# The second router's logits taken from the attention's normalised columns and from eight gate columns of the output projection

### What is the reference?

```python
def ffn(h):                                     # h: layernorm(x), 4096 rows of 256
    logits = h @ gate_w.T                       # 8 experts
    rw, sel = sigmoid(max(logits)), argmax(logits)
    for e in range(8):
        xs = h * (rw * (sel == e))[:, None]
        out += (xs @ w_up[e].T * silu(xs @ w_gate[e].T)) @ w_down[e].T
x = x + 0.5 * ffn(layernorm(x))
x = x + attention(layernorm(x))                 # latent keys and values, softmax over 1024, 8 heads, then @ Wo.T
x = x + 0.5 * ffn(layernorm(x))
```

### What was edited?

The new row is its old value plus the projected attention, and the old value is its deviation (sigma, kept in st[:, 3]) times the normalised row plus a constant that gate_c cancels. So the logits are sigma times the product of the normalised columns xn_t with gate_c, plus the attention's columns times w_vo times gate_c. The first part is made in batch b itself, four tiles at a time at the end of pairs 0 and 1. For the second, w_vo gets eight more columns, w_vo times gate_c, made once in batch 0 at the end of pairs 2 and 3; the projection is 264 columns wide and VectorE adds the last eight to the logits. Turning, copying and gating the new rows, in the loop and after the last batch, is dropped. The diff, cut to its core:

```diff
 QUERY_BLOCKS = (3, 4)
-LAST_PAIRS = ((0, 7), (1, 0), (1, 7), (2, 0))
-BACK_BLOCK = (2, 3)
+GATE_PAIRS = 2
+GATED_ROWS = 4
 ROUTE_PAIR = PAIRS - 1
...
             link(nc.vector.tensor_tensor(inv, inv, diff, ALU.mult))
+            if tag == "att":
+                nc.vector.tensor_tensor(st[:, 3, t0:t1], var, inv, ALU.mult)
             nc.vector.scalar_tensor_tensor(shift, total, -0.5, inv, ALU.mult, ALU.mult) \
...
-        def pe_pair_turn(pe, n):
-            for c in range(DC):
-                for j in range(2):
-                    t = 2 * n + j
-                    x = x_res[:, ds(t * XS + c * P, P)] if not isinstance(t, int) else x_all[:, t, c * P:(c + 1) * P]
-                    last = nc.tensor.transpose(ps_x[:, (2 * c + j) * P:(2 * c + j + 1) * P], x, ident[:, :])
-            last.then_inc(sem("pair_turned"), 1)
-        def act_pair_cols(act, n, i):
-            act.wait_ge(sem("pair_turned"), n + 1)
-            nc.scalar.activation(x_col[:, i % 2, :], ps_x[:, :], ACT.Copy).then_inc(sem("pair_copied"), 1)
-        def pe_pair_logits(pe, n, i):
-            rows = slice(QUAD * i, QUAD * (i + 1))
-            pe.wait_ge(sem("pair_copied"), n + 1)
-            for c in range(DC):
-                last = nc.tensor.matmul(ps_x[rows, 0:2 * P], gate_c[:, c, :], x_col[:, i % 2, 2 * c * P:2 * (c + 1) * P],
-                                        start=(c == 0), stop=(c == DC - 1))
-            last.then_inc(sem("pair_logits"), 1)
-        def dve_pair_keep(dve, n, i):
-            rows = slice(QUAD * i, QUAD * (i + 1))
-            dve.wait_ge(sem("pair_logits"), n + 1)
-            nc.vector.tensor_copy(logit_q[rows, :], ps_x[rows, 0:2 * P]).then_inc(sem("pair_kept"), 1)
-        def pe_back(pe, m, kept):
-            pe.wait_ge(sem("pair_kept"), kept)
+        def pe_row_logits(pe, b, p):
+            for j in range(GATED_ROWS):
+                t = QT * b + GATED_ROWS * p + j
+                for c in range(DC):
+                    last = nc.tensor.matmul(ps_x[:, j * EXPERTS:(j + 1) * EXPERTS], xn_t[:, c, t * P:(t + 1) * P],
+                                            gate_c[:, c, 0:EXPERTS], start=(c == 0), stop=(c == DC - 1))
+            last.then_inc(sem("row_logits"), 1)
+        def dve_row_logits(dve, b, p):
+            dve.wait_ge(sem("row_logits"), GATE_PAIRS * b + p + 1)
+            t0 = QT * b + GATED_ROWS * p
+            to = logits[:, t0 * EXPERTS:(t0 + GATED_ROWS) * EXPERTS].rearrange("p (t e) -> p t e", e=EXPERTS)
+            sigma = st[:, 3, t0:t0 + GATED_ROWS].unsqueeze(2).to_broadcast([P, GATED_ROWS, EXPERTS])
+            nc.vector.tensor_tensor(to, ps_x[:, 0:GATED_ROWS * EXPERTS].rearrange("p (t e) -> p t e", e=EXPERTS),
+                                    sigma, ALU.mult).then_inc(sem("row_logits_kept"), 1)
+        def pe_turn_vo(pe, i):
             for j in range(2):
-                last = nc.tensor.transpose(back_bank(m)[:, j * P:(j + 1) * P], logit_q[:, j * P:(j + 1) * P], ident[:, :])
-            last.then_inc(sem("back_turned"), 1)
-        def dve_back(dve, m):
-            dve.wait_ge(sem("back_turned"), m + 1)
-            to = logits[:, m * QT * EXPERTS:(m + 1) * QT * EXPERTS]
-            nc.vector.tensor_copy(to.rearrange("p (i j e) -> p i j e", i=PAIRS, j=2),
-                                  back_bank(m).rearrange("p (j i w) -> p j i w", j=2, w=QUAD)[:, :, :, 0:EXPERTS]
-                                  .rearrange("p j i w -> p i j w")).then_inc(sem("logits_back"), 1)
+                for c in range(DC):
+                    last = nc.tensor.transpose(ps_x[:, (2 * j + c) * P:(2 * j + c + 1) * P],
+                                               w_vo[:, 2 * i + j, c * P:(c + 1) * P], ident[:, :])
+            last.then_inc(sem("vo_turned"), 1)
+        def act_vo_columns(act, i):
+            act.wait_ge(sem("vo_turned"), i + 1)
+            nc.scalar.activation(row_pairs[:, i, :], ps_x[:, :], ACT.Copy).then_inc(sem("vo_columns"), 1)
+        def pe_gate_vo(pe, i):
+            pe.wait_ge(sem("vo_columns"), i + 1)
+            for j in range(2):
+                for c in range(DC):
+                    last = nc.tensor.matmul(ps_x[:, j * EXPERTS:(j + 1) * EXPERTS],
+                                            row_pairs[:, i, (2 * j + c) * P:(2 * j + c + 1) * P],
+                                            gate_c[:, c, 0:EXPERTS], start=(c == 0), stop=(c == DC - 1))
+            last.then_inc(sem("vo_gated"), 1)
+        def act_gate_vo(act, i):
+            act.wait_ge(sem("vo_gated"), i + 1)
+            nc.scalar.activation(w_vo[:, 2 * i:2 * i + 2, D:D + EXPERTS],
+                                 ps_x[:, 0:2 * EXPERTS].rearrange("p (j e) -> p j e", e=EXPERTS),
+                                 ACT.Copy).then_inc(sem("vo_kept"), 1)
...
                                  ACT.Copy).then_inc(sem("fold_copied"), 1)
-            nc.scalar.activation(w_vo[:, p, :], FOLDED[:, D:2 * D], ACT.Copy).then_inc(sem("fold_copied"), 1)
+            nc.scalar.activation(w_vo[:, p, 0:D], FOLDED[:, D:2 * D], ACT.Copy).then_inc(sem("fold_copied"), 1)
...
-                def logits_kept():
-                    if made[0]:
-                        pe.wait_ge(sem("pair_kept"), PAIRS * (b - 1) + made[0])
+                def logits_kept(p, d):
+                    if (p, d) > (0, BLOCKS - 1):
+                        pe.wait_ge(sem("row_logits_kept"), GATE_PAIRS * b + min(p if d < BLOCKS else p + 1, GATE_PAIRS))
+                    if first_batch and (p, d) > (GATE_PAIRS, BLOCKS - 1):
+                        pe.wait_ge(sem("vo_kept"), p - GATE_PAIRS)
...
                         pe_shift(pe, 2 * g + 1, 1)
-                    i = pair_at(p, d)
-                    if i is not None:
-                        if d == BLOCKS - 1:
-                            shift_copied(2 * g + 2)
-                        logits_kept()
-                        pe_pair_turn(pe, PAIRS * (b - 1) + i)
+                    if d == BLOCKS - 1 and (p < GATE_PAIRS or first_batch):
+                        shift_copied(2 * g + 2)
+                        if p < GATE_PAIRS:
+                            pe_row_logits(pe, b, p)
+                        else:
+                            pe_turn_vo(pe, p - GATE_PAIRS)
...
                     g = PAIRS * b + p
-                    if pair_at(p, d) is not None:
-                        pe_pair_logits(pe, PAIRS * (b - 1) + pair_at(p, d), pair_at(p, d))
-                        made[0] = pair_at(p, d) + 1
-                    if last_batch and (p, d) == BACK_BLOCK:
-                        shift_copied(2 * g + 1)
-                        pe_back(pe, b - 1, PAIRS * b)
+                    if d == BLOCKS - 1 and first_batch and p >= GATE_PAIRS:
+                        pe_gate_vo(pe, p - GATE_PAIRS)
                     if last_batch and (p, d) == (ROUTE_PAIR, 3):
...
                             shift_copied(2 * g)
-                            logits_kept()
+                            logits_kept(p, d)
                         if p == 0:
...
                     for p in range(PAIRS):
-                        last = nc.tensor.matmul(ps_m[t % 2][:, 0:D], att_o[:, p, t * P:(t + 1) * P], w_vo[:, p, :],
+                        last = nc.tensor.matmul(ps_m[t % 2][:, 0:D + EXPERTS], att_o[:, p, t * P:(t + 1) * P], w_vo[:, p, :],
                                                 start=(p == 0), stop=(p == PAIRS - 1))
                     last.then_inc(sem("projected"), 1)
-                def late_turn(i):
-                    pe.wait_ge(sem("att_added"), QT * b + 2 * i + 2)
-                    bank = ps_s[i // 2][:, i % 2, :]
-                    for c in range(DC):
-                        for j in range(2):
-                            x = x_all[:, b * QT + 2 * i + j, c * P:(c + 1) * P]
-                            last = nc.tensor.transpose(bank[:, (2 * c + j) * P:(2 * c + j + 1) * P], x, ident[:, :])
-                    last.then_inc(sem("late_turned"), 1)
                 if last_batch:
...
                 for t in range(QT):
-                    if t == 0 and not first_batch and not last_batch:
-                        shift_copied(2 * PAIRS * (b + 1))
-                        pe_back(pe, b - 1, PAIRS * b)
+                    if t == 0 and first_batch:
+                        pe.wait_ge(sem("vo_kept"), PAIRS // 2)
                     if t == 2:
-                        if not first_batch and not last_batch:
-                            pe.wait_ge(sem("logits_back"), b)
-                        elif not last_batch:
+                        if not last_batch:
                             shift_copied(2 * PAIRS * (b + 1))
...
                     project(t)
-                    if last_batch and t in (3, 5, 7):
-                        late_turn((t - 3) // 2)
                 pe.wait_ge(sem("att_added"), QT * b + QT)
-                if last_batch:
-                    late_turn(PAIRS - 1)
...
                         act_shift(act, 2 * (PAIRS * b + p) + 1, 1)
```

(49 more changed lines are left out.)

### Where does the old version spend its time?

How to read it: one execution, slowest core, us unless ns; L and a number is a source line. 1 busy time by engine, 2 the same in 40 slices (tenths; PEclk the granted TensorE clock), 3 DMA queues, 4 the chain that set the end, 5 groups by cost and what they waited for, 6 DMA issues and landing times.

```text
span 1084.9 us, 14843 instructions
## 1 busy us (share of the span) xinstructions
PE 969.8 (89%) x5084; PEld 521.4 (48%) x5084; DVE 704.3 (65%) x1197; ACT 483.7 (45%) x794; POOL 693.9 (64%) x400
## 2 busy tenths in 40 slices
PE   5799866999899899999999999999999998953995
PEld 4488633444344544444445444444544443532884
DVE  4765487477777747677765676776666686742563
ACT  4673332544444264444433444444244446331562
POOL 1345530899899356777854766786278788826554
PEclk9899966999999999999999999999999999977898
DMA  9465421212212100000010000001000300153421
GB/s 325 126 195 152 138 71 68 64 26 64 64 16 74 69 2 1 1 1 1 1 69 1 1 0 2 1 1 45 24 1 1 117 1 1 36 158 103 120 87 41
DMA packets 41688, 61.52 MB, mean 57 GB/s; under 512 B 7114, under 2 KB 35278, under 8 KB 40592
## 3 DMA queue, kind: packets, MB, share of 16 engines
q1 hardware_dynamic: 23616, 31.26, 8.6%
q0 software_dynamic: 9024, 18.69, 6.6%
q10 hardware_dynamic: 8976, 10.63, 2.8%
HBM read 28.28 MB, written 26.64 MB: 51 GB/s over the span
## 4 chain that ended last, share of the span: by engine, by line
PE 64%; DVE 21%; POOL 5%; issue 4%; ACT 2%; another core or an unknown queue 2%; DMA 1%; POOLq 0%; ACTq 0%; DVEq 0%
PE ps_o L1377 15%; PE ps L1364 10%; DVE maxes L1177 9%; PE ps L1171 8%; PE ps L835 7%; DVE rows_store L1749 6%; PE ps_x L1151 5%; POOL arena_b L1853 4%; PE ps L1530 3%; PE ps_o L853 2%; PE ps_x L1399 2%; PE ps L819 2%; PE ps_x L694 1%; PE ps_x L1243 1%
## 5 line engine op out<-in xcount | busy, mean ns | idle before, releaser
L1177 DVE TENSOR_REDUCE maxes<-ps 128x2 f32<-128x1024 f32 x256 | 310.7, 1217 | 195.2 <-PE ps L1171 194.6
L1853 POOL TENSOR_TENSOR arena_b<-arena_b 128x1024 f32<-128x1024 f32 x112 | 272.4, 2438 | 172.8 <-PE ps_o L1377 137.4
L1853 POOL TENSOR_TENSOR arena_b<-arena_b,hot_store 128x1024 f32<-128x1024 f32 x108 | 263.6, 2440 | 60.5 <-PE ps_o L1377 28.4
L1364 PE MATMUL ps<-q_split,keys_now 64*128 64x512 f32 x1536 | 205.2, 392 | 0.0
L1618 ACT ACTIVATE arena_b<-ps 128x1024 f32<-128x1024 f32 x144 | 143.2, 1022 | 101.5 <-PE ps L1364 101.5
L1364 PEld LDWEIGHTS ps<-q_split,keys_now 64*128 64x128 f32 x1536 | 145.3, 186 | 32.7 <-issue 4.1
L1377 PE MATMUL ps_o<-arena_b,latent_now 128*64 128x512 f32 x576 | 147.2, 613 | 1.3 <-ACT arena_b L1618 1.3
L1618 ACT ACTIVATE hot_store<-ps 128x1024 f32<-128x1024 f32 x112 | 111.9, 1021 | 57.4 <-PE ps L1364 57.4
L1377 PE MATMUL ps_o<-hot_store,latent_now 128*64 128x512 f32 x448 | 115.2, 610 | 2.5 <-ACT hot_store L1618 2.5
L1749 DVE RECIPROCAL rows_store<-rows_store 128x256 f32<-128x256 f32 (+1 forms) x72 | 112.5, 1564 | 6.5 <-ACT rows_store L1629 4.9
L835 PE MATMUL ps<-arena_a,arena_b 128*128 x368 | 102.7, 404 | 1.3 <-DVE arena_b L985 1.2
(11 more groups left out here) (294 smaller groups left out, 1155.9 us busy)
## 6 DMA issues: line engine op xcount, KB each, us to landing
sorted_y<-arena_b ACTq DMA_DIRECT2D x46, 128.0 KB
x_res<-sorted_x SPq DMA_DIRECT2D x32, 130.0 KB
x_res<-x_in SPq DMA_DIRECT2D x4, 1024.0 KB, 13.4
scaled_x<-rows_store SPq DMA_DIRECT2D x16, 256.0 KB, 2.1
keys_now<-keys_next SPq DMA_DIRECT2D x4, 1024.0 KB, 4.6
sorted_x<-blank SPq DMA_DIRECT2D x2, 1560.0 KB
sorted_x<-blank SPq DMA_DIRECT2D x2, 1430.0 KB
arena_a<-w_gu SPq DMA_DIRECT2D x1, 2048.0 KB, 15.6
```

The lines of the kernel that those rows point to most:

```text
L1177: nc.vector.tensor_reduce(maxes[:, 2 * m:2 * m + 2], bank[:, :, :], AX_X, ALU.max) \
L1364: last = nc.tensor.matmul(ps_s[n % 2][:, a, :], keys_now[h, key, k], query[h, p, q], start=False, stop=(kt >= KT - STRIDE and query is q_h ...
L1853: nc.gpsimd.tensor_tensor(t, t, prob(k, kt).rearrange("p a n -> p (a n)"), ALU.add) \
```

### What were the times without the change?

| | before |
|---|---|
| median of 3 runs | 1083.11 us |
| profiled execution, its own time | 1086.77 us |
| its span, first to last instruction | 1084.9 us |
| TensorE / VectorE / ScalarE / GpSimd busy | 969.8 / 704.3 / 483.7 / 693.9 us |
| mean granted TensorE clock | 0.960 of 2.4 GHz |
| 250 to 300 us (in batch 0): TensorE / GpSimd busy | 46.59 / 45.46 of 50 us |
| 400 to 640 us (batches 1 and 2): TensorE / VectorE / GpSimd busy | 232.85 / 160.24 / 163.36 of 240 us |
| chain that ended last, by engine | PE 64%, DVE 21%, POOL 5%, issue 4%, ACT 2% |

### Faster or slower?

New time over old: 1.0071, so slower.

The kernel became 0.7% slower: 1092.97 us (median of 15 runs, 1085.02 to 1099.07) against 1085.7 us for the kernel before (median of 15 runs, 1082.92 to 1090.23; the 1083.11 us above are the median of the first three of them). The ratio is 1.0071, with a 95% interval of 1.0049 to 1.0093. Forecast were 1078.5 us and a range of 1071 to 1088 us.

A forecast was written before the change was run, and what follows sets the result against it. TensorE was taken to bound the attention loop, which sets most of the time. Terms -11 + 5 + 1.8 + 1 - 1.7 = -4.9 us, less 0.3 us for new waits, gave -4.6 us: 1078.5 us, range 1071 to 1088.

The forecast's parts named there:

- price of the row products: Attention loop, each batch: 32 records of eight-column products, paced by weight loads at 0.11 us each, add 3.6 us.
- Three batches gain 11 us: Three later batches: each drops 7.3 us of turns and gate products and adds 3.6 us, gaining 3 x 3.7 us.
- the wider projection: Projection, 256 records: widening from 256 to 264 columns adds 3% of 59.6 us, 1.8 us.
- VectorE's additions: Between projection and bank release: a small addition for each of 32 tiles, mostly hidden, costs 1 us.
- Batch 0: +5 us forecast: Batch 0: row products and folded weights add 6.7 us; perhaps 5 us count, as GpSimd is nearly as busy.
- The end: -1.7 us forecast: Behind the last batch's stop: copies, gate products and turn back go, mean and deviation remain; 1.7 us off, not 5.
- The stop behind the scatter: Last batch: VectorE and ScalarE stand still 8.3 us while the scatter runs; expected to stay, though the main uncertainty.
- The way by which the forecast thought a slower kernel possible: Eight-column products take 0.23 us a record: four batches pay 7.4 us each, fold 5; about 1095 us; slower 0.19.

### Why was the prediction wrong?

**The main cause: TensorE's clock.** The change brings row products, normalised columns times gate: eight bursts of sixteen records of matrix products that stream only eight columns each. Behind four of the eight bursts the granted clock fell from 2.4 to 1.2 GHz, and TensorE bounds this loop (busy for 232.85 of the 240 us from 400 to 640 in the kernel before). With the same products streaming 32 or 128 columns instead of eight, in the same number and place, the clock stayed at 2.4 GHz behind every burst and the kernel took 1085.72 and 1086.26 us, against 1092.91 us with eight columns and 1087.99 us for the kernel before, all on one chip. So about 7 us hang on that width: more than the 4.9 us that were lost on that chip, and about the 7.3 us lost in the first comparison. In the profiles, one fall costs 1.6 to 1.7 us: value products that took 1.94 us for eight records took 2.79, the twelve score records behind them 2.03 instead of 1.55, and where the clock fell in a projection its first sixteen records took 5.49 instead of 3.80. Five falls in the profiled loop (four behind bursts, one in a projection) make about 8 us. The step of the prediction that failed is its price of the row products: it counted their own duration, 3.6 us a batch, and nothing for the clock of what follows them. This is what turned the sign.

The Trainium skill, in "TensorE: Matmul & The Clock Gate", section "What's actually happening", says that a gate sets this clock by how busy the engine has been, at 1.2 or 2.4 GHz. The trace agrees on the two levels, 0.50 and 1.00. The first fall came after 9.60 us of which the engine's records covered 9.54.

**"Three batches gain 11 us" was wrong even at full clock.** The prediction took 7.3 us of old work less 3.6 us of new work for each later batch and counted all of it. In the kernel whose row products stream 32 columns, the three batches, from first exponential to first exponential, or to the projection in the last one, took:

| stretch | before | 32 columns | difference |
|---|---|---|---|
| second batch (385.24 to 581.00; 387.64 to 583.00) | 195.76 | 195.36 | -0.4 |
| third batch (581.00 to 776.17; 583.00 to 779.47) | 195.17 | 196.47 | +1.3, of which 1.7 is the one fall of the clock left |
| last batch, to its projection (776.17 to 935.83; 779.47 to 936.72) | 159.66 | 157.25 | -2.4 |

That is -3.2 us at full clock (-0.4, -0.4 and -2.4), not -11, or -9.6 with what the forecast charged to these stretches for the wider projection and VectorE's additions. The size of the work was nearly right: the new burst takes 1.95 us for 16 records, forecast was 1.8, and the wider projection takes 15.1 instead of 14.7 us a batch, forecast was 0.45 more. But in the second batch TensorE's busy time fell by only 2.5 us (189.51 to 187.00; records that overlap count once), and its waits grew by 2.1. Two of the new waits, 0.55 us each, stand at the end of the third and fourth pair, where the old turns and products went without anything in their place and TensorE then ran into VectorE. In the last batch the waits stayed as they were within 0.2 us, and the saving came through. The waits of TensorE over the second batch, first the changed kernel (with 32 columns they are 2.0 and 1.6 too), then the one before (engine, line, released by: us in total, times, longest):

```profile
PE ps L1517 <- DVE arena_b L1712: 2.0, 1, 2.0
PE ps L1169 <- DVE maxes L1175: 1.6, 5, 0.5
```

```profile
PE ps L1530 <- DVE arena_b L1756: 1.0, 1, 1.0
...
PE ps L1171 <- DVE maxes L1177: 0.5, 3, 0.2
```

TensorE's waits for VectorE's maxima and for its normalisation ahead of the projection grew by 1.1 and 1.0 us. The normalisation is instructive. Its rows in the timeline, changed kernel first, then the one before:

```profile
562.60 2.35 POOL L1809 TENSOR_TENSOR arena_b<-arena_b,hot_store 128x1024 f32<-128x1024 f32 x1
...
562.99 2.52 DVE L1712 TENSOR_TENSOR arena_b<-arena_b,rows_store 128x512 f32<-128x512 f32 x1
...
565.64 0.68 PE L1517 MATMUL ps<-w_vo,arena_b 128*128 128x264 f32 x2 [1.98 <-DVE arena_b L1712]
```

```profile
557.39 2.35 POOL L1853 TENSOR_TENSOR arena_b<-arena_b,hot_store 128x1024 f32<-128x1024 f32 x1 [0.34 <-ACT hot_store L1618]
...
559.76 0.23 DVE L713 COPY logits<-ps_x 128x64 f32<-128x64 f32 x1 [1.04 <-PE ps_x L707]
559.91 0.68 DVE L1756 TENSOR_TENSOR arena_b<-arena_b,rows_store 128x512 f32<-128x512 f32 x1
...
560.73 0.45 PE L1530 MATMUL ps<-w_vo,arena_b 128*128 128x256 f32 x1 [1.01 <-DVE arena_b L1756]
```

Before, a small copy of logits held VectorE back until GpSimd's last sum was over, and the normalisation took 0.68 us. With the copy dropped it starts earlier, beside GpSimd, takes 2.52 us and ends at 565.5 us, 0.6 us behind GpSimd's end at 564.95 (before: 560.6 and 559.7 us, 0.9 us apart). The third batch repeats it: 2.49 us beside the sum, 0.68 us behind it before. In both kernels, then, the projection starts only behind the end of GpSimd's sum, and the turn and the copy that were saved there had been filling a wait. The Trainium skill ("SBUF — State Buffer", section "SBUF: two separate sides") says that a VectorE operation with two inputs in SBUF and a GpSimd operation that reads SBUF lock each other out of a shared pair of ports; 2.52 us beside a GpSimd sum against 0.68 us without one agrees. That the wait of 1.96 us is also what brought the clock down in the third batch's projection is argued from the order of events only, and not shown: the same wait in the second batch was not followed by a fall.

**Batch 0: +5 us forecast (5.7 with its part of the wider projection and the additions), about 4 measured.** It has no old work to drop, gets the row products and the gating of the folded weights, and from its first exponential to the next batch's became 3.7 us longer (187.89 to 385.24 us before, 188.41 to 389.46 after), 4.1 us longer with 32 columns (186.22 to 387.64).

**The end: -1.7 us forecast (-1.0 with the last projection's part), -2.1 measured, in part by luck.** From the first projection of the last batch to the end the kernel before took 149.1 us (935.83 to 1084.9) and the changed one 147.0 (944.94 to 1091.9), 2.1 us less. Behind the stop, up to the first product with the chosen experts of the rows, 1.4 us came off (9.1 us before, 7.7 now), near the forecast. The stop behind the scatter stayed, as forecast, but it took 6.76 us where it was 8.31, which no term of the forecast had, and 0.7 us were lost again further on:

```profile
963.04 6.76 another core or an unknown queue
969.99 0.33 DVE x_res L1775
...
970.79 0.50 another core or an unknown queue
```

**The sum at full clock.** The stages with 32 columns and without the one fall left make -3.2 for the three batches, +4.1 for batch 0 and -2.3 for the end (146.8 us), -1.4 us in all where -4.6 was forecast. The falls of the clock, about 8 us, do the rest. (What precedes the first exponential is left out here: it differs by 2.1 us between two profiled executions of the same changed kernel.)

**The way by which the forecast thought a slower kernel possible did not happen.** It was that the eight-column products take 0.23 us a record because loads and products don't overlap, which gave about 1095 us. They took 0.12 us (1.95 us for 16), so that the measured time lies near those 1095 us is a coincidence. The Trainium skill ("TensorE: Matmul & The Clock Gate", section "LDWEIGHTS (loading the stationary operand)") says that a weight load takes its number of columns divided by 1.2, in ns; for 128 columns that makes an estimate of 107 ns. The measured 0.12 to 0.13 us a record, with 8, 32 or 128 columns streamed, is near it.

### What carries over to other kernels?

In this kernel a product with 128x128 weights took 0.12 to 0.13 us a record whether it streamed 8, 32 or 128 columns, and after sixteen such records with eight columns the clock could fall. So where results of few columns are wanted from wide weights, try the narrow operand repeated (32 columns were enough here, for 0.02 us a burst), or keep the bursts short (four records were followed by no fall), and read the granted clock behind them. Before counting work that is taken from the binding engine, look in each block for the engine that ends just behind it; what is saved beyond that distance comes back as a wait. And look for a line that the change doesn't touch whose mean duration moved, as that of the value products did, from 613 to 622 ns: it points to a lost clock.

### What did the runs show of the hardware that was not expected?

- The granted clock fell to 1.2 GHz while TensorE stood idle for next to nothing: sixteen records with 128x128 weights and eight columns in 1.95 us, records covering 9.54 of the 9.60 us up to the fall. Only four of eight such bursts were followed by a fall, the same four in both profiled executions of the changed kernel. What sets these four apart stays open.
- With 32 columns no burst was followed by a fall, and 128 brought nothing more (1085.72 and 1086.26 us). Bursts of four records with eight columns were not followed by one either.
- The burst's duration hardly depends on the columns: 1.95 us with 8, 1.97 us with 32, 2.05 us with 128.
- In the projections behind a wait of about 1.97 us the clock fell in one of the two middle batches, in the changed kernel and in those whose row products stream 32 and 128 columns, and in both of them where three quarters of the row products were left out; 16 projection records then take 5.49 instead of 3.80 us. In the kernel before, with a wait of 1.01 us there, it did not fall.
- A VectorE operation on 128x512 values with two inputs in SBUF took 2.52 and 2.49 us beside a GpSimd sum, and 0.68 us without one.
